# Mixture-of-experts layers: another eight dense experts, later early units, wider accumulator rows

### Which function is being tuned?

```python
# x: 2048 tokens x 256; 32 experts, INTER = 96, TOP_K = 8, TAU = 0.05
logits = x @ gate_weight.T
probs = softmax(logits)
topv, topi = top_k(probs, TOP_K)
topv = topv / topv.sum(-1)
active = topv * layer_alpha >= TAU        # or the likeliest one, where none is
routing_weights = topv * active / (topv * active).sum(-1)
combine[token, topi] += routing_weights
for e in range(32):
    g, u = split(x @ gate_up_proj[e].T, 2)
    acc += (silu(g) * u) @ down_proj[e].T * combine[:, e]
```

### What was edited?

The dense experts are now numbers 0 to 7 instead of 24 to 31, with weights and routing columns reordered to suit. Of the 16 early units four become front units: their products are issued behind all routing products, and ScalarE and VectorE finish them with the routing weight at once. Seven of the other twelve stand ahead of the rank products. The accumulators and the scattered rows are 264 elements wide; the last eight are zero and are not read back. In the first mixture layer an array of the later attention is cleared in four pieces beside the first four blocks and not in one piece before them.

```diff
--- before.py
+++ after.py
@@ line 40 @@
 NACC = 2
+YC = D + 8
 BEHIND = 2
@@ line 149 @@
         table = dram("table", [TROWS, XC])
-        accs = [[dram(f"acc{n}_{a}", [TROWS, D]) for a in range(NACC)] for n in range(2)]
+        accs = [[dram(f"acc{n}_{a}", [TROWS, YC]) for a in range(NACC)] for n in range(2)]
 
@@ line 231 @@
         hT = sb("hT", [INTER, 2, P])
-        yo = sb("yo", [P, RING, D])
-        pad_to_loaded = sb("pad_to_loaded", [P, 1280])
+        yo = sb("yo", [P, RING, YC])
+        pad_to_loaded = sb("pad_to_loaded", [P, 1280 - RING * (YC - D)])
         dense_s = sb("dense_s", [P, BEHIND, DC])
@@ line 526 @@
         MIN_STEPS = BESIDE + 1
-        EARLY_UNITS, BEFORE_RANKS = NT, 8
+        FRONT = 4
+        EARLY_UNITS, BEFORE_RANKS = NT - FRONT, 7
 
...
 
+        class FrontUnit:
+
+            def __init__(self, j):
+                self.j, self.t, self.ring, self.bank, self.n = j, EARLY_UNITS + j, j % 2, (PDY, PGU[1])[j % 2], EARLY_UNITS + j + 1
+
         class DenseTile:
...
             def pe(self, n):
-                return EARLY_UNITS + 6 * self.g + n
+                return NT + 6 * self.g + n
 
             def act(self, n):
-                return EARLY_UNITS + 5 * self.g + n
+                return NT + 5 * self.g + n
 
             def dve(self, n):
-                return 3 * self.g + n
+                return FRONT + 3 * self.g + n
 
@@ line 699 @@
             eng.wait_ge(s_wd, 32)
-            eng.wait_ge(F.dense_pool, EARLY_UNITS + NT)
+            for j in range(FRONT):
+                f = FrontUnit(j)
+                wait_past(eng, F.dense_added, j - 1)
+                for k in range(KC):
+                    ins = eng.matmul(ps[:, f.bank, :], xnT[:, k, f.t * P:(f.t + 1) * P], wgu_sb[:, k, dense_cols(0)],
+                                     start=k == 0, stop=k == KC - 1)
+                ins.then_inc(F.dense_pe, 1)
+            eng.wait_ge(F.dense_pool, 2 * EARLY_UNITS)
 
@@ line 806 @@
             eng.wait_ge(F.dense_pool, EARLY_UNITS)
-            for t in range(NT):
+            for t in range(EARLY_UNITS):
                 for lo, hi, e in segments(0):
...
                 ins.then_inc(F.dense_pool, 1)
+            for j in range(FRONT):
+                f = FrontUnit(j)
+                eng.wait_ge(F.dense_pe, f.n)
+                wait_past(eng, F.dense_added, j - 1)
+                eng.activation(dense_s[:, f.ring, :], ps[:, f.bank, 0:DC], ACT.Silu).then_inc(F.dense_act, 1)
             def dense_silu(p):
@@ line 822 @@
 
-            beside_tiles = {0: (dense_silu(1), dense_copy_h(0)), 1: (dense_silu(2), dense_copy_h(1)), 2: (dense_copy_h(2),)}
+            def clear(c):
+                def run(d):
+                    if F.n == 0 and isinstance(d.g, int) and d.g == 0:
+                        eng.activation(seen_q[:, 2 * c:2 * c + 2, :, :].rearrange("p g h n -> p (g h) n"),
+                                       zeros[:, 0:P].unsqueeze(1).broadcast_to([P, HEADS // 4, P]), ACT.Copy).then_inc(s_clear, 1)
+                return run
+
+            beside_tiles = {0: (dense_silu(1), dense_copy_h(0), clear(0)), 1: (dense_silu(2), dense_copy_h(1), clear(1)),
+                            2: (dense_copy_h(2), clear(2)), 3: (clear(3),)}
             steps = loaded(eng, F)
-            if F.n == 0:
-                eng.wait_ge(F.made, F.PICKED)
-                eng.activation(seen_q[:, :, :, :].rearrange("p g h n -> p (g h) n"),
-                               zeros[:, 0:P].unsqueeze(1).broadcast_to([P, HEADS, P]), ACT.Copy).then_inc(s_clear, 1)
-
             def copy_x(b):
@@ line 902 @@
             eng.wait_ge(F.dve, d.now)
-            eng.tensor_tensor(all_(act_bf), left[:, :, 0:ES], prob[:, :, 0:ES], ALU.not_equal).then_inc(F.told, 1)
+            eng.tensor_tensor(all_(act_bf), left[:, :, ND:], prob[:, :, ND:], ALU.not_equal).then_inc(F.told, 1)
 
@@ line 910 @@
             both(all_(val), all_(prob), all_(act), ALU.mult)
-            eng.tensor_tensor(all_(cw), all_(val), token_cols(col["rsum"]), ALU.mult).then_inc(F.told, 1)
+            by_token = lambda n: col["rsum"][:, :].unsqueeze(2).broadcast_to([P, NT, n])
+            d.add(eng.tensor_tensor(cw[:, :, 0:ES], val[:, :, ND:], by_token(ES), ALU.mult))
+            eng.wait_ge(F.dve, d.now)
+            eng.tensor_tensor(cw[:, :, ES:], val[:, :, 0:ND], by_token(ND), ALU.mult).then_inc(F.told, 1)
 
@@ line 1027 @@
                 eng.wait_ge(F.y, b.num + 1)
-                eng.tensor_copy(yo[:, b.u, :], ps[:, 6 + b.u % 2, 0:D]).then_inc(F.yo, 1)
+                eng.tensor_copy(yo[:, b.u, 0:D], ps[:, 6 + b.u % 2, 0:D]).then_inc(F.yo, 1)
 
@@ line 1048 @@
                 index_gather(Block(0, c))
+            eng.wait_ge(F.dense_pool, EARLY_UNITS)
+            did(eng.memset(yo[:, :, D:], 0.0))
+            for j in range(FRONT):
+                f = FrontUnit(j)
+                eng.wait_ge(F.dense_act, f.n)
+                for lo, hi, e in segments(0):
+                    ins = eng.scalar_tensor_tensor(out=early_h[:, f.t, lo:hi], in0=dense_s[:, f.ring, lo:hi], scalar=cw[:, f.t, e:e + 1],
+                                                   in1=ps[:, f.bank, DC + lo:DC + hi], op0=ALU.mult, op1=ALU.mult)
+                ins.then_inc(F.dense_added, 1)
             def next_index(b):
@@ line 1064 @@
             eng.tensor_tensor(flat, flat, incoming[:, i * U * D:(i + 1) * U * D], ALU.add).then_inc(F.dense_added, 1)
-            eng.wait_ge(F.dense_added, 3 * NT + i + 1)
+            eng.wait_ge(F.dense_added, FRONT + 3 * NT + i + 1)
             xs = flat.rearrange("p (k t c) -> p k t c", k=KC, c=D)
@@ line 1113 @@
                 eng.wait_ge(F.scat[u], steps * 16 + 16)
-            eng.wait_ge(F.dense_pe, EARLY_UNITS + 6 * NT)
+            eng.wait_ge(F.dense_pe, NT + 6 * NT)
 
@@ line 1132 @@
                 eng.dma_start(incoming[:, i * U * D:(i + 1) * U * D].rearrange("p (t c) -> p t c", c=D),
-                              F.accs[0][rows, :].rearrange("(t p) c -> p t c", p=P)).then_inc(F.sums[i], 16)
+                              F.accs[0][rows, 0:D].rearrange("(t p) c -> p t c", p=P)).then_inc(F.sums[i], 16)
                 if (i + 1) * U > NT - BEHIND:
...
                 for k in range(KC):
-                    eng.dma_start(staged(i)[:, k, :, :], F.accs[1][rows, :].rearrange("(k t p) c -> k p t c", k=KC, p=P)[k])\
+                    eng.dma_start(staged(i)[:, k, :, :], F.accs[1][rows, 0:D].rearrange("(k t p) c -> k p t c", k=KC, p=P)[k])\
                        .then_inc(F.sums[i], 16)
@@ line 1418 @@
             eng.wait_ge(V.ln.xt, NT)
-            eng.wait_ge(s_clear, 1)
+            eng.wait_ge(s_clear, 4)
             for j in range(PAIRS - LAG):
@@ line 1687 @@
                     eng.dma_start(accs[n][a].rearrange("(t p) c -> p t c", p=P),
-                                  zeros[:, 0:D].unsqueeze(1).broadcast_to([P, TROWS // P, D])).then_inc(s_acc[n][a], 16)
+                                  zeros[:, 0:YC].unsqueeze(1).broadcast_to([P, TROWS // P, YC])).then_inc(s_acc[n][a], 16)
             experts_sync(eng, ffn[0])
@@ line 1751 @@
     gu = f("ffn_gate_up_proj").transpose(2, 0, 1)
-    dense = gu[:, ES:].reshape(D, ND, 2, INTER).transpose(0, 2, 1, 3).reshape(D, 2, ND * INTER // DC, DC)
+    dense = gu[:, :ND].reshape(D, ND, 2, INTER).transpose(0, 2, 1, 3).reshape(D, 2, ND * INTER // DC, DC)
     dense = dense.transpose(0, 2, 1, 3).reshape(D, ND * GU)
-    wgu = np.concatenate([gu[:, :ES].reshape(D, ES * GU), dense], 1).reshape(KC, P, E * GU).transpose(1, 0, 2)
+    wgu = np.concatenate([gu[:, ND:].reshape(D, ES * GU), dense], 1).reshape(KC, P, E * GU).transpose(1, 0, 2)
     down = f("ffn_down_proj").transpose(2, 0, 1)
-    wd = down[:, :ES]
-    wdd = down[:, ES:].transpose(1, 0, 2).reshape(ND * INTER // P, P, D).transpose(1, 0, 2)
+    wd = down[:, ND:]
+    wdd = down[:, :ND].transpose(1, 0, 2).reshape(ND * INTER // P, P, D).transpose(1, 0, 2)
     arrays = dict(x=f("attn_a_x").reshape(T, D), wa=wa, wb=wb, gate=gate, wgu=wgu, wd=wd, wdd=wdd,
```

More of the change, by code:

```diff
@@ L559, in pe @@
             def pe(self, n):
-                return EARLY_UNITS + 6 * (NT - BEHIND) + self.nth(n)
+                return NT + 6 * (NT - BEHIND) + self.nth(n)
             def act(self, n):
-                return EARLY_UNITS + 5 * (NT - BEHIND) + self.nth(n)
+                return NT + 5 * (NT - BEHIND) + self.nth(n)
             def dve(self, n):
-                return 3 * (NT - BEHIND) + self.nth(n)
+                return FRONT + 3 * (NT - BEHIND) + self.nth(n)
         def behind(beside_tiles):
```

### What did one profiled run look like?

The page is one execution under the profiler, slowest core; times in us unless marked ns, Lnnn a source line. Parts: engine busy times, 40 slices in busy tenths (PEclk is TensorE's granted clock), DMA queues, the critical chain, the costliest instruction groups (busy, mean ns, idle before and its releaser), DMA issues.

```text
span 1141.3 us, 24286 instructions
## 1 busy us (share of the span) xinstructions
PE 972.2 (85%) x6632; PEld 733.8 (64%) x6633; DVE 666.3 (58%) x2646; ACT 520.7 (46%) x1333; POOL 623.7 (55%) x716
## 2 busy tenths in 40 slices
PE   4879859999997737999999999998777599999963
PEld 3657437777775436777777777776734377777742
DVE  4365753434433287888888888885457444433434
ACT  2223373333333245677667766766224633333320
POOL 1011215877788644666666666665121267877871
PEclk9986879999999968999999999999578899999997
DMA  8951003555555540000000000000520045555557
GB/s 329 320 205 37 10 22 61 88 89 83 88 87 87 71 143 1 1 3 1 2 2 2 2 2 2 2 2 1 212 93 0 27 75 88 88 89 84 89 77 235
DMA packets 56910, 82.81 MB, mean 73 GB/s; under 512 B 9488, under 2 KB 51728, under 8 KB 56208
## 3 DMA queue, kind: packets, MB, share of 16 engines
q0 software_dynamic: 25344, 36.78, 19.7%
q1 hardware_dynamic: 30752, 43.14, 11.1%
q10 hardware_dynamic: 720, 1.65, 0.4%
HBM read 48.37 MB, written 33.18 MB: 71 GB/s over the span
## 4 chain that ended last, share of the span: by engine, by line
PE 34%; DVE 13%; issue 7%; DMA 5%; POOL 2%; SPq 1%; ACT 0%; DVEq 0%; POOLq 0%; ACTq 0%
DVE ps L1574 4%; PE ps L1399 4%; PE ps L708 3%; PE ps L1369 3%; PE ps L1384 3%; DMA acc<-yo,sidx 3%; PE ps L651 3%; PE ps L756 3%; PE ps L732 3%; PE ps L1328 2%; PE ps L774 2%; DMA wgu_sb<-wgu 2%; DVE top L1574 2%; PE ps L1332 1%; PE ps L1343 1%
## 5 line engine op out<-in xcount | busy, mean ns | idle before, releaser
L1102 POOL DMA_INDIRECT acc<-yo,sidx x132 | 209.1, 1584 | 46.2 <-issue 35.7
L1574 DVE CUSTOM_DVE_ANT_0 ps<-ps,cst 128x256 f32<-128x256 f32 x512 | 206.0, 451 | 48.4 <-PE ps L1369 46.8
L1665 POOL TENSOR_SCALAR_AFFINE_SELECT expd<-expd 128x512 f32<-128x512 f32 x256 | 157.8, 634 | 105.2 <-ACT expd L1517 100.5
L1092 POOL DMA_INDIRECT xg<-table,gidx x132 | 130.0, 985 | 127.3 <-DVE gidx L1015 66.9
L1517 ACT ACTIVATE expd<-ps 128x512 f32<-128x512 f32 x256 | 147.9, 602 | 75.7 <-PE ps L1384 74.7
L708 PE MATMUL ps<-wgu_sb,xnT 128*128 128x512 f32 x256 | 122.7, 605 | 0.0
L1036 DVE SCALAR_TENSOR_TENSOR dense_h<-dense_s,cw,ps 128x96 f32<-128x96 f32 (+2 forms) x224 | 50.7, 286 | 119.5 <-ACT dense_s L816 119.5
L756 PE MATMUL ps<-wgu_sb,xgT 128*128 x528 | 110.5, 332 | 1.4 <-DVE hh L1022 1.1
L1022 DVE SCALAR_TENSOR_TENSOR hh<-sg,xg,ps 128x96 f32<-128x96 f32 x132 | 41.5, 314 | 111.1 <-ACT sg L842 95.9
L732 PE MATMUL ps<-wd_sb,dense_hT 128*128 128x256 f32 x384 | 98.3, 380 | 1.8 <-ACT dense_hT L822 1.8
L816 ACT ACTIVATE dense_s<-ps 128x256 f32<-128x256 f32 x64 | 24.5, 383 | 152.0 <-PE ps L708 152.0
(11 more groups left out here) (225 smaller groups left out, 2055.1 us busy)
## 6 DMA issues: line engine op xcount, KB each, us to landing
wgu_sb<-wgu SPq DMA_DIRECT2D x2, 6144.0 KB, 17.9
acc<-zeros SPq DMA_DIRECT2D x4, 2176.0 KB, 27.2
expd<-acc SPq DMA_DIRECT2D x8, 512.0 KB, 6.6
xnT<-acc SPq DMA_DIRECT2D x16, 256.0 KB, 6.7
wd_sb<-wd SPq DMA_DIRECT2D x1, 2304.0 KB, 28.7
xg<-table,gidx POOLq DMA_INDIRECT x132, 2.9
acc<-yo,sidx POOLq DMA_INDIRECT x132, 3.8
x_res<-x SPq DMA_DIRECT2D x4, 512.0 KB, 10.6
```

Of the source, the lines that this page charges most:

```text
L1092: eng.indirect_dma_start(out=xg[:, b.u, :], out_offset=None, in_=table, in_offset=bass.IndirectOffsetOnAxis(ap=gidx[:, b.u:b.u + 1], axis=0))\
L1102: eng.indirect_dma_start(out=F.accs[b.u % NACC], out_offset=bass.IndirectOffsetOnAxis(ap=sidx[:, b.u:b.u + 1], axis=0), in_=yo[:, b.u, :], ...
L1574: eng.tensor_tensor_reduce(out=scores, in0=scores, in1=cc(f"mask{at.slot}"), scale=1.0, scalar=-BIG, op0=ALU.add, op1=ALU.max, accum_out=t ...
L1665: eng.affine_select(out=e, in_=e, compare_op=ALU.is_ge, fill=0.0, base=0, pattern=[[0, 4], [-sign, P]], channel_multiplier=sign).then_inc( ...
```

### How fast was the old version?

| what | value |
|---|---|
| median of 3 runs | 1143.03 us (1142.13 to 1143.4) |
| profiled execution, its own time / its span | 1143.14 us / 1141.3 us |
| busy share: TensorE, VectorE, GpSimd, ScalarE | 85%, 58%, 55%, 46% |
| mean granted TensorE clock | 0.934 |
| software DMA queue (all gathers and scatters) | 25,344 packets, 36.78 MB |
| from 1000 to 1080 us: TensorE busy, GpSimd busy | 79.57 us, 63.64 us |
| scatters (L1102): issue, from issue to landing | 1.587 us, 3.8 us (medians) |
| block transposes (L747) that begin after 1081 us | 8 |

### Did it help?

The edit saved 3.3% of the run time.

The changed kernel takes 1104.95 us (median of 4 runs, 1103.88 to 1105.76) against 1143.22 us for the kernel before on the same chip: a ratio of 0.9667, 95% interval 0.9653 to 0.9681. It is 38.3 us faster.

The account below looks back on a forecast made before the run. The prediction took TensorE as full beside the dense tiles and GpSimd as setting the pace after them, 3.18 us a block; 1143 - 9.5 (routing) - 12 (scatter) - 1 (clearing) = about 1120 us, range 1098 to 1137.

Parts of the forecast that it names:

- the number of blocks: Block loops: which experts are dense changes the block count in steps of four, some 10 us each; not in the sum.
- its rival: Slower case: new eight carry fewer tokens, four or eight blocks more per layer, three 12.7 us steps, about 1170 us; slower 0.08.
- The failed step: Blocks behind the dense tiles: uncut 1,056-byte rows cut scatter issue from 1.59 to about 1.0 us; 20 x 0.6 = 12 us.
- a block at 2.6 us: Behind the dense tiles: with the shorter scatter issue, a block takes about 2.6 us in place of 3.18.
- Moving four units out of the routing: Both routings: four early units moved into TensorE's later idle stretch gain 5.2 and 7.3 us, 9.5 us net.
- The deduction: Both layers: an estimated 1.5 us lost in each, as front units wait for banks and VectorE.
- The array cleared in pieces: First mixture layer: clearing the array in pieces gives about 1 us.

### Why the prediction came near, and which of its steps failed

The forecast was 1120 us with a range of 1098 to 1137; the kernel takes 1104.95 us. The time lies inside the range, but the sum behind it had a term that is zero and left out the largest one.

- **The main cause is the number of blocks.** With experts 0 to 7 dense, the other 24 fill one step of four blocks less in each layer, 124 blocks in place of 132. The choice of experts alone took the kernel before from 1143.22 to 1117.56 us, 25.7 of the 38.3 us, and one empty step more in each layer of the changed kernel cost 25.2 us. The prediction named this effect, with about 10 us for a step (12.7 us in its rival), and left it out of the sum as no row showed the loads. It was not wrong on the mechanism; the term was missing. A step measured 12.6 to 12.8 us. It costs that much because the lost steps lie behind the dense tiles, where GpSimd issues a scatter (1.584 us), a gather (0.984 us) and two gaps of 0.30 us per block, full or empty.
- **The failed step: that rows of 1,056 bytes cut the scatter's issue to about 1.0 us, worth 12 us.** The issue stayed at 1.584 us, and with rows of 256 elements put back the changed kernel takes 1105.0 us. The premise was that a scatter costs more than a gather because its row is cut in two, read from the count of packets. With the add taken out of the scatter (the sums of the sparse experts are then missing), rows and bytes unchanged, the issue fell to 0.988 us and the packets of a gather and scatter from 192 to 96: the cost and the packets belong to the add. The Trainium skill, page "DMA: Bandwidth & Descriptors", section "Rules for kernel authors", says that an accumulating DMA reads its destination and writes it later; the landing time, 3.9 us with the add and 2.5 us without, is in line with that. The Trainium skill, same page, section "Anatomy of one DMA", calls descriptor generation a small, variable part of a DMA's fixed time; here the add puts 0.6 us per scatter on GpSimd's issue, and no run shows how much of that is descriptor generation. Behind the dense tiles, where GpSimd sets the pace, that is 0.6 us a block.
- **What a shorter scatter would give: the block was sized right, the total was not.** The forecast had a block at 2.6 us behind the dense tiles; with the plain scatter it is 2.57 us. But the kernel was 10.5 us faster with 12 blocks there, where 0.6 us a block would give 7 us. In the first layer the last eight scatters, behind the last gather, begin within 10.9 us and not 15.7 us; the rest of the difference was not taken apart.
- **Moving four units out of the routing: the total was sized a little small, and its parts missed both ways.** The forecast was 5.2 us in the first routing and 7.3 us in the second, less 1.5 us in each for front units that wait: 9.5 us net. With all 16 units back in the routing the changed kernel takes 1119.12 us, 14.2 us more. Of these, 10.1 us are the routings: the first gathers come 3.6 and 6.5 us later, so the first routing gave less than forecast. Between the kernel before and the changed one it is 2.8 and 7.1 us. The deduction was too large: from the first gather to the first block's transpose the changed kernel takes 0.2 and 1.2 us longer than the kernel before (4.22 against 4.06 us, 4.68 against 3.48 us).
- **A gain that the forecast did not have: the clock behind the front units.** In the kernel before, TensorE idled some 8 us ahead of the first block of the first layer, its granted clock stood at 0.50 (1.2 GHz), and the first four dense products took 3.62 us. With front units in that stretch the clock is at 1.00 (2.4 GHz) when the blocks begin and the same products take 1.88 us. The fifth gather, which waits for the first block's hidden values, follows the first by 9.59 and 9.38 us in the two layers; before it was 11.34 and 9.74 us, and with all units back in the changed kernel 11.42 and 11.46 us. So this gain is about 2 us against the kernel before and about 4 us against the changed kernel without front units. The Trainium skill, page "TensorE: Matmul & The Clock Gate", section "Part 1: The HAM clock gate", says that the array gets half or full clock by how busy it has been; the trace agrees, 0.50 in the 8 us without work and 1.00 behind front units. The kernel before shows it in the windows view, with the clock behind the busy times:

```profile
158.00:166.00 8.00, 0.00 (x0) 0.00 (x0) 2.20 (x11) 8.00 (x28) 3.11 (x3) 0.50 0.13 39
```

and in its timeline right behind:

```profile
166.59 3.62 PE L708 MATMUL ps<-wgu_sb,xnT 128*128 128x512 f32 x4
```

- **The array cleared in pieces: about 1 us was forecast, and no run shows a gain.** It was not tried alone. The experts alone leave 38.3 - 25.7 = 12.6 us for everything else, close to the 9.9 us and 2 us that the traces of the kernel before and of the changed one show for the units. Taken out of the changed kernel the moved units measured 14.2 us, on intervals of about 2 us either way. The changed kernel with all units back in the routing differs from the kernel before with the other experts only in the wider rows, which do nothing, and in the clearing; it takes 1119.12 us against 1117.56 us, with intervals that overlap. So what is left for the clearing cannot be told from zero. Part of the 1.6 us between them may be the clock's: in the second layer, where nothing is cleared, the first four dense products took 3.08 us in the kernel with the experts alone and 3.62 us in the one without front units.

The near hit is partly luck: two errors ran against each other, 12 us forecast for the width that were not there and 25.7 us from the block count that were not in the sum, and the 15 us between forecast and result are mostly 25.7 - 12 = 13.7 us. With the block count of the kernel before, that is with the two empty steps, the changed kernel takes 1130.12 us, still inside the range. With a scatter as short as the forecast had it, that is without the add, it takes 1093.55 us, below the range. So the time lies inside the range because the failed term was not there to add to the missing one.

### What carries over to other kernels?

Where a loop's length is read from the data and rounded up, count its turns first, in the groups' "x" column: one step of four blocks less in each layer gave 25.7 us here, more than any other part of the change, and where GpSimd's issue sets the pace empty blocks cost as much as full ones. Before crediting a transfer's size with its cost, change one property at a time; two DMAs that differ in size and in the add say nothing about either alone. Independent TensorE work that delays a routing was worth more in the idle stretch behind it, where the clock here was also up for what followed (1.00 against 0.50).

### What did the runs show of the hardware that was not expected?

- A scatter of 128 rows that adds takes GpSimd 1.584 us to issue, whether its rows are 1,024 or 1,056 bytes; one that only writes rows of 1,056 bytes takes 0.988 us, about what a gather does (0.97 to 0.98 us).
- The add doubles the packets that the profile counts for a gather and scatter (192 against 96) and the queue's share of DMA time (19.8% against 10.2%), with the same 35.06 MB.
